# Layer 1 of a graph network: the node-row read as PE's first step, and the middle and low parts cast at lags 5 and 7

### What is the reference?

```python
# layer 1 (second half of _L0_gnn_ref)
w = _edge_weights(edge_attr, fc1_w1, fc1_b1, fc1_w2, fc1_b2)      # relu(edge_attr @ w1 + b1) @ w2 + b2
wa = w[:, :NS * NS].reshape(E, NS, NS)
wb = w[:, NS * NS:].reshape(E, NV, NS)
s = s0[dst]
v = v0[dst]
path_a = jnp.einsum('ei,eij->ej', s, wa)
path_b = jnp.einsum('eic,ec,eij->ej', v, sh1, wb) * float(1.0 / np.sqrt(3.0))
msg = (path_a + path_b) * float(1.0 / np.sqrt(NS + NV))
node1 = _seg_mean(msg, src, N)
return _bn_scalar(node1, bn1_gs, bn1_bs)
```

### What does the change do?

In layer 1's list for PE, `read_window` of group i comes ahead of `weights_first` of group i-1, where it came behind it. In ACT's list the middle cast goes from lag 4 near the end of the iteration to lag 5 as second step, and the low cast from lag 5 to lag 7. In DVE's list `without_middle` goes from lag 3 to lag 4. Layers 0 and 2 keep their lists; the work of every step is unchanged.

```diff
@@ block.tensor
                     else:
-                        pipelined(pe, [(1, weights_first), (0, read_window), (1, weights_second), (OFFSET * U + 5, sum_block)])
+                        pipelined(pe, [(0, read_window), (1, weights_first), (1, weights_second), (OFFSET * U + 5, sum_block)])
@@ block.scalar
                     else:
-                        pipelined(act, [(5, low), (4, high), (0, find_reads), (0, take_rows), (after + 3, relative), (4, address),
-                                        (after + 3, measure), (4, middle), (after + 4, find_which)])
+                        pipelined(act, [(7, low), (5, middle), (4, high), (0, find_reads), (0, take_rows), (after + 3, relative), (4, address),
+                                        (after + 3, measure), (after + 4, find_which)])
@@ block.vector
                     else:
-                        pipelined(dve, [(after + 6, add_block), (0, along_products), (3, without_middle), (0, along_sums), (1, reduce),
+                        pipelined(dve, [(after + 6, add_block), (0, along_products), (4, without_middle), (0, along_sums), (1, reduce),
                                         (0, multiply_first), (after + 3, find_which), (2, without_high), (0, multiply_second)])
```

### What does the profiler show before the change?

One profiled execution on the slowest core, in us unless ns is written; L12 is line 12 of the kernel. 1 busy time (PEld: TensorE's weight loads), 2 busy tenths in 40 slices (PEclk: granted clock), 3 DMA queues, 4 the chain that ended last, 5 costly groups with the idle time before them and its releaser, 6 DMA issues. The chain is left out here.

```text
span 14037.7 us, 332519 instructions
## 1 busy us (share of the span) xinstructions
PE 9682.2 (69%) x70369; PEld 5690.5 (41%) x70370; DVE 10947.9 (78%) x24695; ACT 7266.7 (52%) x20881; POOL 9021.0 (64%) x9389
## 2 busy tenths in 40 slices
PE   2888787877778437766666666664377777777776
PEld 2545555555555324444444444443223333333332
DVE  7888999999999666677777777777677777777776
ACT  0656777777777534455555555555433333333332
POOL 0777766666666217776666666663277777777775
PEclk9999999999999668788888888886688888888887
DMA  1333333334333223333333333332122222222221
GB/s 73 91 87 98 103 102 103 102 102 103 103 103 102 63 60 62 61 67 63 65 64 64 65 63 64 65 65 48 41 40 40 40 40 40 40 40 40 40 40 31
DMA packets 1487782, 942.28 MB, mean 67 GB/s; under 512 B 780995, under 2 KB 1395115, under 8 KB 1486267
## 3 DMA queue, kind: packets, MB, share of 16 engines
q1 hardware_dynamic: 1187672, 796.44, 25.0%
q0 software_dynamic: 300000, 144.60, 5.8%
HBM read 729.67 MB, written 210.18 MB: 67 GB/s over the span
## 5 line engine op out<-in xcount | busy, mean ns | idle before, releaser
L1192 POOL DMA_INDIRECT sorted<-payload_1w,dest_1w x3125 | 3007.3, 962 | 1504.1 <-issue 926.6
L1192 POOL DMA_INDIRECT sorted<-payload_0w,dest_0w x3125 | 3033.9, 971 | 1302.3 <-issue 823.4
L761 POOL DMA_INDIRECT rows_2w<-x_tab,idx_2w x3125 | 2956.6, 946 | 1337.0 <-issue 952.4
L1237 PE MATMUL ps_w_1w<-w_sb,hid_1w 128*128 128x320 f32 x6250 | 2534.3, 547 | 1036.0 <-DVE prod_1w L1423 1034.8
L810 PE MATMUL ps_w_2w<-rel_parts,onehot_2w 128*128 128x272 bf16 x9375 | 1907.1, 321 | 1024.7 <-DVE prod_2w L1005 964.9
L1237 PE MATMUL ps_w_0w<-w_sb,hid_0w 128*128 128x320 f32 x6250 | 2051.4, 460 | 339.9 <-DVE prod_0w L1423 268.2
L1237 PEld LDWEIGHTS ps_w_1w<-w_sb,hid_1w 128*128 128x128 f32 x6250 | 1342.9, 233 | 1635.5 <-DVE prod_1w L1423 1170.8
L871 ACT ACTIVATE in_window_2w<-distance_2w,ones 128x640 f32<-128x640 f32 x625 | 517.3, 828 | 2317.0 <-PE ps_sum_2w L826 2316.9
L1005 DVE TENSOR_TENSOR prod_2w<-ps_w_2w,rows_2w 128x544 f32<-128x544 f32 x1250 | 1030.9, 862 | 607.0 <-DMA rows_2w<-x_tab,idx_2w 593.9
L810 PEld LDWEIGHTS ps_w_2w<-rel_parts,onehot_2w 128*128 128x128 bf16 x9375 | 722.0, 105 | 1910.7 <-DVE prod_2w L1005 1099.9
L826 PE MATMUL ps_sum_2w<-in_window_2w,msg_2w 128*32 128x128 f32 x6250 | 1425.1, 315 | 4.5 <-DVE msg_2w L1041 4.5
(11 more groups left out here) (301 smaller groups left out, 15390.7 us busy)
## 6 DMA issues: line engine op xcount, KB each, us to landing
got_0w<-sorted SPq DMA_DIRECT2D x875, 120.0 KB, 2.0
targets_0w<-short SPq DMA_DIRECT2D x625, 160.0 KB
targets_1w<-short SPq DMA_DIRECT2D x625, 160.0 KB
types_2w<-short SPq DMA_DIRECT2D x625, 160.0 KB
feat_0w<-eaT SPq DMA_DIRECT2D x625, 120.0 KB
hidden<-hid_0w SPq DMA_DIRECT2D x625, 120.0 KB
hid_1w<-hidden SPq DMA_DIRECT2D x625, 120.0 KB
got_1w<-sorted SPq DMA_DIRECT2D x875, 65.0 KB, 1.8
```

The source lines that it names most:

```text
L761: nc.gpsimd.indirect_dma_start(out=rows[:, u, g, :], out_offset=None, in_=table, in_offset=bass.IndirectOffsetOnAxis(ap=idx[:, u, frm, g:g ...
L1192: nc.gpsimd.indirect_dma_start(out=table, out_offset=bass.IndirectOffsetOnAxis(ap=dest[:, u, g:g + 1], axis=0), in_=payload[:, u, g, :], i ...
L1237: mm = nc.tensor.matmul(ps_w[:, g, 0:W], hid[:, u, g * P:(g + 1) * P], w2_sb[:, layer, :], start=True, stop=True)
```

### How fast was the old version?

| what | value |
|---|---|
| time, median of 3 runs | 14038.48 us (14037.4 to 14041.89) |
| the profiled execution's own time | 14039.53 us |
| its span | 14037.7 us |
| busy: PE / PE weight loads | 9682.2 us (69%) / 5690.5 us (41%) |
| busy: DVE | 10947.9 us (78%) |
| busy: ACT | 7266.7 us (52%) |
| busy: POOL | 9021.0 us (64%) |
| mean granted TensorE clock | 0.869 |
| layer 1's scatters, POOL L1192 | 3125 of 962 ns mean |

### Faster or slower?

New time over old: 0.9631, so faster.

| | before | after |
|---|---|---|
| time, median | 14040.18 us (4 runs) | 13522.3 us (4 runs, 13520.74 to 13523.96) |
| profiled span | 14037.7 us | 13518.9 us |
| busy: DVE | 10947.9 us (78%) | 10982.3 us (81%) |
| busy: POOL | 9021.0 us (64%) | 9030.0 us (67%) |

The ratio of the times is 0.9631, 95% interval 0.9614 to 0.9648: 518 us less. The work is the same, so the busy times hardly move; what went is idle time in layer 1.

The account below looks back on a forecast made before the run. POOL's scatters, 6.31 us a group, were to bind in layer 1's second stage, with 6.45 taken; 479 x (7.44 - 6.45) = 474 us saved gave 13570 us, 8 times in 10 between 13495 and 13720.

Parts of the forecast that it names:

- DVE's wait for the middle cast: Layer 1, second stage: DVE idles until ACT's middle cast, 516.1 us over 2500 us, 1.54 us of every group.
- The change cuts the loop twice: Layer 1, second stage: rows no longer behind the multiply, middle cast ahead of them; DVE alone would need 5.90 us.
- POOL as the next limit: Layer 1, second stage: POOL's 6.31 us a group binds once the loop is cut; as hard limit it gives 541 us.
- 6.45 us a group: Second-stage pace taken, above POOL's 6.31, as DVE should still wait some 1.5 us in one iteration of five.
- The way to the other side: Layer 1, both stages: low cast's lag 7 stalls ACT at the high cast, 0.2 us a group, 14150 us; slower: 0.04.

### Why was the prediction right?

**The main cause.** In the second stage of layer 1, when block sums run beside the groups, a loop over DVE, PE, ACT and DVE set the pace: PE's read of the node rows stood behind weights that waited for DVE's multiply, ACT's middle cast stood behind the copy of these rows, and DVE waited for that cast at the head of its next iteration. The change cut the loop, and the pace fell from 7.47 to 6.355 us a group, where POOL's scatters bind. 479 groups x (7.44 - 6.355) = 520 us, with 7.44 us from the longer stretch of 6100 to 9400 us before; 518 us were measured.

**DVE's wait for the middle cast was the loss: right.** It was 516.1 us in 2500 us before and has gone from the list of waits. How it came about is seen best where PE waited for DVE's add; the timeline of the kernel before there:

```profile
7511.98 0.25 DVE L1499 TENSOR_TENSOR sums_1w<-ps_block_1w,sums_1w 128x96 f32 x1
...
7512.62 0.85 PE L1282 MATMUL ps_block_1w<-got_1w,which_1w 128*128 128x48 bf16 x20 [5.17 <-DVEq L1502]
...
7517.68 0.24 DVE L1462 TENSOR_TENSOR low_rest_1w<-rest_1w,payload_1w 128x80 f32<-128x80 f32 x1 [4.97 <-ACT payload_1w L1337]
```

DVE's own add at 7511.98 let PE begin its block sum at 7512.62; sum, weights, read, row copy and cast followed in a row, and DVE stood still for 4.97 us.

**"The change cuts the loop twice": right, and either cut would have done.** The lags are the casts at lags 5 and 7 with DVE's subtraction at lag 4, the read is `read_window` as PE's first step. The lags alone gave 13524.75 us, the read alone 13551.51 us, both together 13522.3 us. With the read alone DVE still waited for the cast in one group of five, 0.54 us a group on the mean, and a group took 6.41 us. So the two parts do not add up; what the second one brings is 29 us if it is the lags and 2 us, no more than the runs scatter, if it is the read.

**POOL as the next limit: right, and closer than forecast.** A memset of 0.55 us in POOL behind each group's scatters, 1.05 us with its gap, cost 643 us in the changed kernel, 1.03 us for each of the 625 groups. In the kernel before the same work cost 145.5 us, about what its first stage alone should pay (146 groups x 1.05 = 153 us). Its second stage hid it: a group took 7.42 us there, 7.47 without the memset, and POOL's wait for the payload shrank from 391.2 us to 28.1 us. The pace of the second stage was thus POOL's after the change and not POOL's before it. How much further DVE would have let the pace fall is not shown, since no run made POOL's work smaller.

The busy shares would have named another engine. From 6500 to 9000 us after the change DVE is busy 2229.18 us (89%) and POOL 1900.41 us (76%), yet POOL's added time is paid in full: the 568.8 us that POOL idles as "issue" are gaps of 0.3 us between its scatters. They stand ahead of every scatter, whether or not its payload has long been ready, and belong to the scatters. The Trainium skill, "Perfetto Trace Analysis", section "Identifying the Most-Contended Engine", says to take the engine with the highest occupancy as the most contended one, and calls occupancy, for GpSimd too, a fair measure of how close an engine is to its roofline. This trace differs: by occupancy it would be DVE, and the measurement decides for POOL.

**The step that was mis-sized: 6.45 us a group where 6.355 was measured.** The prediction took 0.14 us a group of DVE's remaining wait on top of POOL's 6.31 us, though on its own terms (5.90 us, and 1.5 us in one group of five) DVE would need 6.20 us, less than POOL. The wait is there, 125.4 us in 393 groups or 0.32 us a group, but not in the form foretold: it is 124 waits of 1.0 us on the mean, none over 1.6 us, and not one of 1.5 us in every fifth group. It belongs to DVE's account, 5.67 us busy + 0.32 + 0.21 for its wait behind its own add = 6.20 us; the 0.16 us up to the pace are other short gaps of DVE. Two limits side by side give the larger one, not a sum. POOL never ran short of payloads: from 6500 to 9000 us each payload was complete at least 3.3 us, and 6.0 us in the median, before the first scatter of its group, against 0.9 us in the kernel before. What POOL's pace lost against 6.31 is in the scatters themselves: a group is 5 x (0.966 busy + 0.305 idle) = 6.355 us in the second stage, 5 x (0.958 + 0.305) = 6.31 us in the first stage of the kernel before. This step made the forecast 13570 us, 48 us too high, inside its range.

**The way to the other side did not come about.** It was that the low cast's lag of 7 leaves a payload slot too short a time for its scatter to land, so that each group would cost 0.2 us over the kernel before; for 625 groups that is 125 us, so 14165 us and not the 14150 us stated. ACT does wait for scatters to land after the change, 372.3 us in 2500 us where it did not in this stretch before, but POOL does not run dry by it, and the kernel with the lags alone took the same time as with both parts. With the memset in POOL after the change this wait grew to 746.3 us while POOL never waited for a payload over its ordinary gap. So it is ACT that is held back by POOL's pace here, and not POOL by ACT.

### What carries over to other kernels?

A step's place in an engine's list decides what it waits for: a cast whose input has long been ready becomes late if it stands behind a step of another chain. Look for the wait that ends last, follow it over the engines until it comes back to its start, and cut that loop at one place; here a second cut of the same loop gave 2 us or 29 us of 518. Then read the next limit as the largest of each engine's own account, with fixed gaps between its instructions counted in, and test it by adding a known piece of work to that engine.

### What did the runs show beyond expectation?

A 128x512 f32 memset on POOL was dearer than its own 0.546 us: the gap to the next scatter became 0.81 us instead of 0.30, so that the pair cost 1.05 us a group. How much of the 0.51 us is due to the semaphore that the next memset waits for was not separated.

A denser DVE slowed POOL only a little, but where the two met it shows. From 6500 to 9000 us DVE went from 75% to 89% busy, and the scatters from 1611.17 / 1674 = 0.962 to 1900.41 / 1967 = 0.966 us each. After the change the scatters that overlapped a bf16 compare of DVE (`which_1w`, L1489) took 0.980 us on the mean and the others 0.960, and all 17 that took over 1.1 us overlapped one. These compares run in the second stage only, which fits its scatters of 0.966 us against 0.958 in the first. The memset shows it from the other side: with it in the kernel after, a compare that overlapped a memset took 0.484 us on the mean and the others 0.284. The Trainium skill, "SBUF — State Buffer", section "SBUF: two separate sides", says that some DVE operations lock POOL out of a shared port pair and keep it from writing the descriptors of its DMAs. These numbers agree in direction, and the price for the scatters is small; that the ports are the cause was not tested.
